# Routed-expert layer on one core: nine early expert tiles instead of six, an earlier choice of them, a split room and new last orders

**Profile.** The page is one execution under the profiler, slowest core; times in us unless marked ns, Lnnn a source line. Parts: engine busy times, 40 slices in busy tenths (PEclk is TensorE's granted clock), DMA queues, the critical chain, the costliest instruction groups (busy, mean ns, idle before and its releaser), DMA issues.

```text
span 866.9 us, 19476 instructions
## 1 busy us (share of the span) xinstructions
PE 814.9 (94%) x6910; PEld 655.9 (76%) x6911; DVE 583.2 (67%) x1359; ACT 274.3 (32%) x550; POOL 304.6 (35%) x425
## 2 busy tenths in 40 slices
PE   7879899999999999999999898779999999999995
PEld 3457677678677677677677676668999999999994
DVE  7988878888888988888988847636344444444442
ACT  2324223434434434434434233321222222222220
POOL 8211431414714615615615633634122222222222
PEclk9999999999999999999999899979999999999998
DMA  8999995101001001000000001975555555554540
GB/s 255 280 310 317 307 310 144 49 1 51 25 2 51 26 2 50 25 2 26 26 2 26 26 2 44 371 248 178 203 174 175 175 178 180 177 183 175 178 152 1
DMA packets 69718, 110.59 MB, mean 128 GB/s; under 512 B 5261, under 2 KB 54287, under 8 KB 69648
## 3 DMA queue, kind: packets, MB, share of 16 engines
q1 hardware_dynamic: 66240, 101.17, 37.3%
q0 software_dynamic: 3408, 8.46, 2.6%
HBM read 66.94 MB, written 43.58 MB: 128 GB/s over the span
## 4 chain that ended last, share of the span: by engine, by line
PE 90%; DVE 4%; ACT 3%; issue 2%; DMA 0%; POOL 0%; POOLq 0%; SPq 0%; DVEq 0%; ACTq 0%
PE bank L845 16%; PE bank L856 16%; PE bank L767 7%; PE bank L735 7%; PE bank L778 7%; PE bank L747 7%; PE bank L545 5%; PE bank L697 4%; PE bank L713 4%; PE bank L661 4%; PE bank L554 2%; PE bank L689 2%; PE bank L583 2%; PE bank L575 1%; PE bank L830 1%
## 5 line engine op out<-in xcount | busy, mean ns | idle before, releaser
L1141 POOL TENSOR_TENSOR rstd<-vare,minus_half 128x1 f32<-128x1 f32 x96 | 55.7, 582 | 271.2 <-DVE vare L1406 270.8
L845 PEld LDWEIGHTS bank<-xsT,fc 128*128 128x128 f32 x1248 | 147.8, 195 | 3.8 <-issue 2.1
L845 PE MATMUL bank<-xsT,fc 128*128 128x128 f32 x1248 | 148.5, 278 | 1.4 <-ACT xsT L1020 0.7
L1027 ACT ACTIVATE relu<-bank 128x512 f32<-128x512 f32 x78 | 46.4, 597 | 207.6 <-PE bank L845 207.6
L856 PE MATMUL bank<-pj,act 128*128 x416 | 94.2, 380 | 1.0 <-issue 1.0
L1397 DVE TENSOR_TENSOR sm<-bank,upto 128x512 f32<-128x512 f32 x128 | 79.3, 682 | 19.9 <-PE bank L661 19.9
L856 PEld LDWEIGHTS bank<-pj,act 128*128 128x128 f32 x416 | 77.0, 190 | 10.6 <-issue 1.2
L1196 POOL TENSOR_TENSOR mrstd<-mvare,minus_half 128x1 f32<-128x1 f32 x39 | 22.1, 568 | 163.8 <-DVE mvare L1585 163.8
L767 PE MATMUL bank<-n1T,w1s 128*128 128x256 f32 x256 | 69.4, 395 | 3.2 <-ACT hT L996 2.2
L735 PE MATMUL bank<-n1T,w1s 128*128 128x256 f32 x256 | 67.5, 386 | 2.9 <-ACT hT L979 2.4
L778 PE MATMUL bank<-w2s,hT 128*128 128x256 f32 x256 | 66.2, 387 | 1.5 <-ACT hT L996 1.3
(11 more groups left out here) (236 smaller groups left out, 1455.2 us busy)
## 6 DMA issues: line engine op xcount, KB each, us to landing
fc<-in_fc SPq DMA_DIRECT2D x39, 1024.0 KB, 5.0
routed_rows<-empty SPq DMA_DIRECT2D x64, 520.0 KB, 9.9
pj<-in_pj SPq DMA_DIRECT2D x8, 1024.0 KB, 14.0
xs<-routed_rows SPq DMA_DIRECT2D x39, 130.0 KB, 2.0
x<-in_x SPq DMA_DIRECT2D x8, 512.0 KB, 3.7
xT<-in_xT SPq DMA_DIRECT2D x7, 512.0 KB, 4.8
w1s<-in_w SPq DMA_DIRECT2D x1, 1024.0 KB, 8.0
w2s<-in_w SPq DMA_DIRECT2D x1, 1024.0 KB, 8.9
```

Of the source, the lines that this page charges most:

```text
L845: last = nc.tensor.matmul(h_bank[n][:, chunk(f)], fc[:, s, k, chunk(4 * n + f)], xsT[:, k, :], start=(k == 0), stop=(k == KT - 1))
L1027: nc.scalar.activation(relu[:, n], src[:], ACT.Relu).then_inc(M["relu"].sem, 1)
L1141: nc.gpsimd.tensor_tensor(rstd[:, n, c], vare[:, n, c], minus_half[:], ALU.pow)\
```

**Timings so far.**

| | value |
|---|---|
| runs, median (lowest to highest) | 870.26 us (868.93 to 872.49) |
| profiled execution, its own span | 866.9 us |
| PE busy | 814.9 us, 94% |
| DVE, ACT, POOL busy | 67%, 32%, 35% |
| chain that ended last, PE's share | 90% |
| loads of pj (8 x 1024 KB) | issued 540.8 to 563.6 us, 14.0 us to landing (median) |
| PE not busy, 530 to 580 us | 12.2 us of 50 (ten stretches of 5 us, summed) |
| up of the second early tile | 6.32 us, from 569.1 us |

**Reference program.**

```python
h = layernorm(x + attn(x) @ Wo + bo)          # flow attention, 16 heads, causal sums along the sequence
r = layernorm(h + gelu(h @ W1 + b1) @ W2 + b2)
x = layernorm(x + r)
e = argmax(softmax(x @ router_w.T))           # one of 8 experts for each token
x = layernorm(x + square(relu(x @ expert_fc[e])) @ expert_proj[e].T)
```

**Modification.**

`EARLY` goes from 6 to 9 and `EARLY_GROUP` from 4 to 3, so nine early tiles are chosen in the counting of the fourth group. The attention room is laid out in another order, with two spare tiles, so that the loads of rows and of `fc` wait for the group's scaled keys (`kp`) and those of `pj` for the last attention output (`wo`, `st`), where all waited for `h1b`. The last lists of all engines are new. The lists of PE and DVE stand here, and those of ACT and POOL are changed in the same way.

```diff
 XBUF = 3
 FE = HD // P
 NO_TOKEN = 1 << 20
-EARLY, EARLY_GROUP = 6, 4
+EARLY, EARLY_GROUP = 9, 3
+assert (EARLY - 1) * P < (EARLY_GROUP + 1) * T - E * (P - 1)
 LATE = SLOTS - EARLY
 LAST_PERIODS = G + 1
+EARLY_ROOM, DOWN_ROOM = 512, 2784
...
 PE_LAST = [
-    ("b_turn", 7, 0), ("b_turn", 7, 1), ("b_up", 7, 0), ("b_down", 7, 0), ("b_up", 7, 1), ("b_down", 7, 1),
-    ("b_up", 7, 2), ("d_count", 5, 0), ("b_down", 7, 2), ("b_up", 7, 3), ("b_up", 7, 4), ("b_down", 7, 3),
-    ("b_down", 7, 4), ("b_up", 7, 5), ("c_route", 6, 0), ("b_up", 7, 6), ("b_down", 7, 5), ("c_route", 6, 1),
-    ("b_up", 7, 7), ("b_down", 7, 6), ("b_down", 7, 7), ("c_route", 6, 2), ("c_route", 6, 3), ("c_logit", 6, 0),
-    ("m_turn", 0, 0), ("c_back", 6, 0), ("m_up", 0, 0), ("d_count", 6, 0), ("c_route", 7, 0), ("m_turn", 1, 0),
-    ("c_route", 7, 1), ("c_route", 7, 2), ("m_up", 1, 0), ("c_route", 7, 3), ("c_logit", 7, 0), ("m_turn", 2, 0),
-    ("c_back", 7, 0), ("m_down", 0, 0), ("m_up", 2, 0), ("m_down", 1, 0), ("m_turn", 3, 0), ("d_count", 7, 0),
-    ("m_up", 3, 0), ("m_turn", 4, 0), ("m_down", 2, 0), ("m_up", 4, 0), ("m_down", 3, 0), ("m_turn", 5, 0),
-    ("m_up", 5, 0), ("m_down", 4, 0),
+    ("b_turn", 7, 0), ("m_turn", 0, 0), ("b_turn", 7, 1), ("d_count", 5, 0), ("b_up", 7, 0), ("m_turn", 1, 0),
+    ("b_up", 7, 1), ("b_down", 7, 0), ("b_up", 7, 2), ("b_down", 7, 1), ("b_up", 7, 3), ("b_down", 7, 2),
+    ("b_up", 7, 4), ("c_route", 6, 0), ("b_down", 7, 3), ("c_route", 6, 1), ("b_up", 7, 5), ("c_route", 6, 2),
+    ("b_down", 7, 4), ("b_up", 7, 6), ("c_route", 6, 3), ("b_down", 7, 5), ("c_logit", 6, 0), ("b_up", 7, 7),
+    ("c_back", 6, 0), ("m_up", 0, 0), ("d_count", 6, 0), ("b_down", 7, 6), ("b_down", 7, 7), ("m_up", 1, 0),
+    ("c_route", 7, 0), ("m_turn", 2, 0), ("m_down", 0, 0), ("c_route", 7, 1), ("m_up", 2, 0), ("c_route", 7, 2),
+    ("c_route", 7, 3), ("m_turn", 3, 0), ("c_logit", 7, 0), ("c_back", 7, 0), ("m_down", 1, 0), ("d_count", 7, 0),
+    ("m_up", 3, 0), ("m_turn", 4, 0), ("m_down", 2, 0), ("m_up", 4, 0), ("m_turn", 5, 0), ("m_down", 3, 0),
+    ("m_up", 5, 0), ("m_turn", 6, 0), ("m_down", 4, 0), ("m_up", 6, 0), ("m_turn", 7, 0), ("m_down", 5, 0),
+    ("m_up", 7, 0), ("m_turn", 8, 0), ("m_down", 6, 0), ("m_up", 8, 0), ("m_down", 7, 0),
 ]
 
...
 DVE_LAST = [
...
+    ("c_sum2", 6, 0), ("c_sum2", 6, 1), ("c_sum3", 6, 0), ("c_sum2", 6, 2), ("c_sum3", 6, 1), ("c_sum2", 6, 3),
+    ("d_count", 5, 0), ("c_sum3", 6, 2), ("c_sum3", 6, 3), ("b_half", 7, 0), ("c_sum2", 7, 0), ("c_sum3", 7, 0),
+    ("c_choose", 6, 0), ("c_sum2", 7, 1), ("m_square", 0, 0), ("b_add", 7, 0), ("d_count", 6, 0), ("c_sum2", 7, 2),
+    ("c_sum3", 7, 1), ("m_square", 1, 0), ("c_sum2", 7, 3), ("c_sum3", 7, 2), ("c_sum3", 7, 3), ("m_finish", 0, 0),
+    ("m_square", 2, 0), ("c_choose", 7, 0), ("m_finish", 1, 0), ("d_count", 7, 0), ("d_tiles", 7, 0),
+    ("m_square", 3, 0), ("m_finish", 2, 0), ("m_square", 4, 0), ("m_finish", 3, 0), ("m_square", 5, 0),
+    ("m_finish", 4, 0), ("m_square", 6, 0), ("m_finish", 5, 0), ("m_square", 7, 0), ("m_finish", 6, 0),
+    ("m_square", 8, 0), ("m_finish", 7, 0),
 ]
...
-        wqkvo = s1("wqkvo", [P, 4, KT, D])
+
+        wqkv = s1("wqkv", [P, 3, KT, D])
...
         total_ex = s1("total_ex", [P, L // T])
+        empty = s1("empty", [P, ROW])
+        in_block = s1("in_block", [P, 4])
+        residue, chunk_of = s1("residue", [P, HPT]), s1("chunk_of", [P, NC])
+        spare_room = s1("spare_room", [P, EARLY_ROOM])
+
+        kT = s1("kT", [P, 2, KT, T])
+        qs = s1("qs", [P, KT, T])
...
         xat = s1("xat", [P, 2, KT, P])
+        wo_s = s1("wo", [P, KT, D])
+        bo = s1("bos", [P, D])
+        down_room = s1("down_room", [P, DOWN_ROOM])
+        g1, be1 = s1("g1s", [P, D]), s1("be1s", [P, D])
         xb = s1("xb", [P, NC, D])
...
-            ev["h1b"].wait(sp, G - 1, NC)
+            ev["kp"].wait(sp, G - 1, KT)
+            sp.wait_ge(spare_in, 16)
+            for g in range(G):
+                sp.wait_ge(gone[g], 16 * E)
             sp.wait_ge(rt, R_EARLY)
-            for half, groups in ((0, EARLY_GROUP // 2 + 1), (1, EARLY_GROUP // 2)):
+            for half, groups in ((0, EARLY_GROUP // 2 + 1), (1, (EARLY_GROUP + 1) // 2)):
                 sp.wait_ge(scattered[half], 16 * NC * groups)
             early = [(of_tile(expert, j, E - 1), of_tile(at_tile, j, E * NT)) for j in range(3)]
             for s in range(3):
                 load_rows(0, s, early[s][1])
                 load_up(0, s, early[s][0])
+            early = [(of_tile(expert, j, E - 1), of_tile(at_tile, j, E * NT)) for j in range(3, 6)]
+            ev["wo"].wait(sp, G - 1, NC)
+            ev["st"].wait(sp, G - 1, NC)
             for e in range(E):
                 load_expert(e)
-            early = [(of_tile(expert, j, E - 1), of_tile(at_tile, j, E * NT)) for j in range(3, 6)]
-            for s in range(3):
-                load_up(1, s, early[s][0])
-                load_rows(1, s, early[s][1])
+            for t in range(1, EARLY // 3):
+                for s in range(3):
+                    load_up(t, s, early[s][0])
+                    load_rows(t, s, early[s][1])
+                if t + 1 < EARLY // 3:
+                    early = [(of_tile(expert, j, E - 1), of_tile(at_tile, j, E * NT)) for j in range(t * 3 + 3, t * 3 + 6)]
             sp.wait_ge(rt, R_EXPERT)
             late = [of_tile(expert, EARLY + s, E - 1) for s in range(3)]
             for s in range(2):
-                load_up(2, s, late[s])
+                load_up(EARLY // 3, s, late[s])
             sp.wait_ge(rt, R_DONE)
             late_rows = [of_tile(at_tile, EARLY + s, E * NT) for s in range(3)]
-            sp.wait_ge(spare_in, 16)
             for half in range(2):
                 sp.wait_ge(scattered[half], 16 * NT // 2)
-            load_rows(2, 0, late_rows[0])
-            load_rows(2, 1, late_rows[1])
-            load_up(2, 2, late[2])
-            load_rows(2, 2, late_rows[2])
-            with sp.Fori(3, SLOTS // 3) as t:
+            load_rows(EARLY // 3, 0, late_rows[0])
+            load_rows(EARLY // 3, 1, late_rows[1])
+            load_up(EARLY // 3, 2, late[2])
+            load_rows(EARLY // 3, 2, late_rows[2])
+            with sp.Fori(EARLY // 3 + 1, SLOTS // 3) as t:
...
-            turn_rows(2, 0)
+            turn_rows(EARLY // 3, 0)
...
-            three_tiles(2, False)
-            with pe.Fori(3, SLOTS // 3 - 1) as t:
+            three_tiles(EARLY // 3, False)
+            with pe.Fori(EARLY // 3 + 1, SLOTS // 3 - 1) as t:
```

More of the change, by code:

```diff
@@ L165 @@
 ACT_LAST = [
[L166 to L172, removed]
+    ("b_turn", 7, 0), ("m_rows", 0, 0), ("b_turn", 7, 1), ("b_up", 7, 0), ("b_up", 7, 1), ("b_up", 7, 2),
+    ("c_row", 6, 0), ("b_up", 7, 3), ("c_row", 6, 1), ("b_up", 7, 4), ("c_route", 6, 0), ("c_row", 6, 2),
+    ("c_route", 6, 1), ("b_up", 7, 5), ("c_row", 6, 3), ("c_route", 6, 2), ("b_up", 7, 6), ("c_route", 6, 3),
+    ("c_logit", 6, 0), ("m_hidden", 0, 0), ("b_up", 7, 7), ("m_rows", 1, 0), ("c_row", 7, 0), ("m_hidden", 1, 0),
+    ("c_route", 7, 0), ("m_rows", 2, 0), ("c_row", 7, 1), ("c_row", 7, 2), ("c_route", 7, 1), ("c_row", 7, 3),
+    ("c_route", 7, 2), ("c_route", 7, 3), ("c_logit", 7, 0), ("m_rows", 3, 0), ("m_hidden", 2, 0), ("m_rows", 4, 0),
+    ("m_hidden", 3, 0), ("m_hidden", 4, 0), ("m_rows", 5, 0), ("m_rows", 6, 0), ("m_hidden", 5, 0),
+    ("m_hidden", 6, 0), ("m_rows", 7, 0), ("m_rows", 8, 0), ("m_hidden", 7, 0), ("m_hidden", 8, 0),
 ]
@@ L186 @@
 POOL_LAST = [
[3 rows of a table removed]
-    ("d_count", 6, 0), ("m_store", 0, 0), ("m_store", 1, 0), ("d_count", 7, 0), ("m_store", 2, 0), ("m_store", 3, 0),
-    ("m_store", 4, 0), ("m_store", 5, 0),
[3 rows of a table added]
+    ("m_store", 0, 0), ("d_count", 6, 0), ("m_store", 1, 0), ("d_count", 7, 0), ("m_store", 2, 0), ("m_store", 3, 0),
+    ("m_store", 4, 0), ("m_store", 5, 0), ("m_store", 6, 0), ("m_store", 7, 0), ("m_store", 8, 0),
 ]
@@ L234, in build @@
         unread = sb("unread", [P, 1])
+        parity = sb("parity", [P, 2])
         early, early_i = sb("early", [P, E]), sb("early_i", [P, E], I32)
@@ L271, in s1 @@
             return sb(name, shape, dt, part1)
-        wqkvo = s1("wqkvo", [P, 4, KT, D])
+        wqkv = s1("wqkv", [P, 3, KT, D])
         bq, bk = s1("bqs", [P, KT]), s1("bks", [P, KT])
-        bv, bo, g1, be1 = (s1(n, [P, D]) for n in ("bvs", "bos", "g1s", "be1s"))
+        bv = s1("bvs", [P, D])
         head_of = s1("head_of", [P, HPT])
@@ L285, in build @@
         qT = s1("qT", [P, KT, T])
-        kT = s1("kT", [P, 2, KT, T])
-        qs = s1("qs", [P, KT, T])
         cc = s1("cc", [P, 2, KT, T])
@@ L294, in build @@
         total_ex = s1("total_ex", [P, L // T])
+        empty = s1("empty", [P, ROW])
[4 more added lines that the diff above has]
+        qs = s1("qs", [P, KT, T])
         vpad = s1("vpad", [P, 2, NC, H // 2, 4 * DH])
-        parity = s1("parity", [P, 2])
         qm = s1("qm", [P, 2, KT, T])
```

(15 more changed lines are left out.)

**Estimate beforehand.** PE was taken to bound the kernel, busy 94% of the span. From 870.3 us, 9.7 won before 580 us, 4.5 lost in period 7 and 0.5 for the clock gave about 865.5 us, range 858 to 872 us.

**Effect.** Change in run time: -0.47%.

The changed kernel takes 868.6 us, the median of 20 runs, beside 871.42 us for 20 runs of the kernel before. The ratio is 0.9953 with a 95% interval of 0.9934 to 0.9972: about 4 us, half a per cent, faster. The two medians are only 2.8 us apart; the ratio goes by the fast runs alone and leaves out one run of the changed kernel at 895.22 us, with a granted clock of 0.931. The profiled execution has a span of 865.5 us (866.9 before).

The account below looks back on a forecast made before the run.

Parts of the forecast that it names:

- The holes before 580 us: Between 530 and 580 us PE waits about 12 us for rows; new lists put three ups and a down there, winning 9.7 us.
- pj by 552 us: With loads released at the last attention output, about 528 us, 8 MB at 350 to 390 GB/s land by about 552 us.
- The choice in period 7: Choosing early tiles holds DVE 5.5 us ahead of the value eviction; with 1 us of slack, about 4.5 us are lost.
- No harm in period 8: Choosing the early tiles held DVE 5.5 us in period 8 without harm, since no projections stand behind it.
- The strongest way to the other side: Full half-clock stretch in period 7 loses 8 us, waits at 530 to 580 us stay, 4 us won: 874 us.

**Why the prediction was right, and which of its steps were off.**

The prediction was 865.5 us, 4.8 us below the 870.26 known then, as a gain of 9.7 us less a loss of 5.0. The kernel became 0.47% faster (ratio 0.9953, 0.9934 to 0.9972), about 4 us. The forecast gave 0.52 to a gain of over half a per cent and 0.37 to a smaller change; the measured gain lies just below that bound, and its interval (0.28% to 0.66%) spans it. The main cause of so small a result is that a gain and a loss largely cancel. The new last lists, together with the earlier loads that they need, shorten the stretch from the sixth group's router step to the matmuls of tile 9 by 8.5 us (103.27 to 94.75 us). The earlier choice of the early tiles lengthens period 7, from the fourth group's router step to the fifth's, by 6.0 us (64.22 to 70.24 us). With the choice alone put back into period 8, period 7 was 64.21 us again and the kernel ran at 0.9883 (0.9834 to 0.9933) of the time before.

*The holes before 580 us.* The prediction said that PE waits there for rows, runs at half clock, and that three ups and a down would go into the holes. They did, and the stretch of 565 to 570 us went from a granted clock of 0.50 to 1.00. From the sixth group's router step to the last one it took 40.9 us instead of 45.4, with two blocks of 3.6 us more done: 11.6 us, more than the 9.7 forecast. The forecast let nothing go back behind that step, but 3.1 us did, which leaves the 8.5. The new lists leave holes of their own around 575 to 581 us; the clock fell to 0.67 for the stretch from 580 us, and the down there took 5.40 us instead of 3.71, which is 1.7 of the 3.1 us.

*pj by 552 us.* This step was off. The loads of `pj`, the weights of the downs, started behind the last attention output at 534.9 us and not 528, mainly since period 7 had pushed everything back, and they moved about 350 GB/s, the low end of the range used; the last was issued at 550.3 us and landed after 560 us. It did no harm, because the first down is at 569.6 us and waited 0.86 us for DVE. The forecast had also put the late first down of the kernel before on the landing of `pj`. With the new room and the earlier loads but the old lists, the last of these loads was issued at 546.6 us, 17 us earlier than before, and the first down still came right behind the last router step, at 580.8 us: the list alone holds it there. With the new lists the earlier loads do count: with every expert load of the changed kernel held back as far as in the kernel before, PE waited 6.57 us for the first rows and 6.00 us for `pj`, and the kernel took 1.0101 (1.0047 to 1.0155) of the time before.

*The choice in period 7.* The forecast was 5.5 us of DVE time for the chain of small steps that chooses the tiles, 1 us of slack before the first key-query product, so 4.5 us lost, and 0.5 us for the clock. The mechanism was right. That 6.0 us came for 5.0 is in part luck, as sizes were off both ways. The chain took 6.3 us, and with 0.4 us from the counting ahead of it DVE came out 6.7 us late. But DVE had a slack of its own that the forecast did not count: in the kernel before it waited 1.46 us for PE ahead of the second half of the value eviction. So the eviction ended 5.0 us late and the key-query product started 4.5 us late, after a wait of 3.97 us. This product and the next group of matmuls then ran at half clock, 2.09 and 1.74 us instead of 1.15 and 1.13, which is 1.5 us, three times the half microsecond put down for it. In the kernel before with only the choice moved, the chain took the forecast 5.5 us, the product started 3.25 us late, and with a longer half-clock stretch period 7 again took 6.0 us more. Its time, 1.0018 (0.9988 to 1.0049), was not told from the one before. In its profiled execution period 8 was 2.5 us shorter, but one execution does not show why ten timed runs were so little slower.

The chain is 21 operations on up to 72 numbers a row, one behind the other on DVE; most of those on 128x8 take 0.17 us, and an operation on 128x512 in SBUF, the on-chip buffer, only 0.69. The Trainium skill, on the page "VectorE: DVE Perf Modes", section "The TRN2 errata — SBUF-src ops pay a fixed extra latency per instruction", says that VectorE operations that read SBUF run slower than specified by a fixed cost per instruction and not by a constant factor; these two durations agree.

*No harm in period 8.* The forecast was that the chain costs nothing in the period where it stood before, as no projections and scans stand behind it there. This held as far as PE's waits show it: the chain took 5.4 us there in the kernel before, and PE's two waits behind the router step, 1.57 and 0.47 us, were the same to a hundredth with the chain moved away. The lengths of the period do not tell, as the granted clock moves them too: 57.6 us in the kernel before and 56.5 in the changed kernel with the choice put back, 58.6 in the changed kernel and 55.1 in the kernel before with the choice moved.

*The strongest way to the other side* was 874 us, with a full half-clock stretch in period 7 (8 us lost there) and only 4 us won later. The half-clock stretch came in part (6.0 us lost); the later gain was twice as large (8.5 us).

What the nine tiles themselves bring: with the choice in period 8, six early tiles ran at 0.9848 (0.9797 to 0.9898) and nine at 0.9883 (0.9834 to 0.9933), so nothing is seen from tiles 6 to 8. The room and the loads without the lists gave 1.0034 (0.9996 to 1.0071): `pj` was there early and nobody used it. The gain belongs to lists and loads together.

What stays open: the profiled executions differ by 1.4 us and the timed runs by about 4. Period 8 differs by up to 3.5 us between the profiled executions (58.64 and 55.10 us), mostly with the clock that was granted, and no run here isolates what decides it.

**What to carry to other kernels.**

A chain of small operations on an in-order engine delays whatever stands behind it in that engine's list. Two things are taken off its length: the waits that this engine had of its own between the chain and the result that the busy engine needs, and the slack of that engine in front of the result. Here they took 2.2 us off a delay of 6.7, half-clock matmuls behind the gap added 1.5, and the 6.0 us cost more than half of the gain of 8.5. So look in the trace for both kinds of slack, and put the chain into a period where they exist. An earlier load and a new order can each be worth nothing alone and 8.5 us together, so before moving a load look at what stands ahead of its user in that engine's list.

**What the runs showed of the hardware.**

The same idle time of PE was followed by a stretch at the half level of the clock (1.2 instead of 2.4 GHz) in one execution and not in another. In the kernel before, PE waited 1.57 and 0.47 us at the start of period 8, and the granted clock was 0.50 from 480 to 485 us. With only the choice of tiles moved, the same step of period 8 had the same two waits, and the clock stayed 1.00. The Trainium skill, on the page "TensorE: Matmul & The Clock Gate", section "Part 1: The HAM clock gate", says that the array's clock has a full and a half rate and goes back to half when the array has idled; the two levels agree with the durations here (2.09 and 1.15 us for the same product).

The way to the fourth group's logits, the same instructions in the same order, took 410.30 us in the changed kernel and 416.40 us in the one with the choice put back, which differs only later; the granted clock of the first 100 us was 0.98 and 0.93.
